# Interpolated rows fetched by indirect transfers, and query tiles moved beside the scores, in one fused kernel

### Which function is being tuned?

```python
# x: (4, 512, 512) f32, cond: (4, 512) f32
ix = (cond + 1.0) * 0.5 * 511                 # one position for each of 512 output columns
x0 = floor(ix); w1 = ix - x0; w0 = 1.0 - w1
u = w0 * x[b][:, clip(x0)] + w1 * x[b][:, clip(x0 + 1)]
q, k, v = bitlinear(u, wq), bitlinear(u, wk), bitlinear(u, wv)   # u @ (sign(w) * mean|w|).T
x = x + bitlinear(causal_attention(q, k, v), wo)                 # 32 query heads, 8 kv heads, width 16
x = x + expert_layer(gru_scan(cond, x))       # 512 steps in sequence, then top-2 of 16 experts
return x
```

### What was edited?

The four row positions of each partition are computed once for all batches. For every batch eight indirect transfers on GpSimd's queue then fetch the lower and the upper row of `xT` for each of four tiles of 128 output rows. ScalarE multiplies each by its share (`u_portion`), one addition makes the interpolated tile (`u_whole`, on VectorE for batch 0 and on GpSimd later), and it is split into halves as before. The hat weights and the 64 matmuls are gone. Of batch 0's eight query tiles two are computed ahead of the scores and six beside them; their splits stand between VectorE's row maxima, as does the sum over wo. `QUOTA` is new for the first three batches. With `interpolate` gone, the generator `beside_scores` begins with `out_product` for batches 1 to 3.

```diff
         NP = 2 * NG
-        QUOTA = ([4, 4, 5, 6] * 8, [4, 5, 6, 7] * 8, [4, 5, 6, 7] * 8,
+        EARLY_Q = 2
+        SPLIT_AT = {3: 2, 5: 3, 7: 4, 11: 5, 13: 6, 15: 7}
+        QUOTA = ([6] * 8 + [1, 0, 0, 0, 0] + [4, 4, 4, 5] * 4 + [5] * 3, [4] * 8 + [3, 3, 4, 4] * 6, [4] * 8 + [3, 3, 4, 4] * 6,
                  [0] * 2 + [8] * 4 + [0] * 4 + [6] * 22)
...
-        SCALES_AT = next(g for g in range(QT * ST) if sum(QUOTA[0][:g + 1]) > 4 * KT * KT)
+        SCALES_AT = next(g for g in range(QT * ST) if sum(QUOTA[0][:g + 1]) > (QT - EARLY_Q) * 2 * KT)
...
+            sp.dma_start(pos[:], a["cond"]).then_inc(pos_in, 16)
+            sp.dma_start(rowbase[:], a["rowbase"]).then_inc(pos_in, 16)
             sp.dma_start(cst[:], a["cst"]).then_inc(cst_in, 16)
...
+            def fetch_lines(b):
+                need(pool, u_lo, b * KT)
+                for k in range(KT):
+                    for x in range(2):
+                        nc.gpsimd.indirect_dma_start(out=lines[:, x, k], out_offset=None, in_=a["xT"],
+                                                     in_offset=bass.IndirectOffsetOnAxis(ap=near[:, x, b * KT + k:b * KT + k + 1], axis=0)).then_inc(
+                                                         lines_in[k], 16)
 
...
+            pool.wait_ge(near_ready, 2)
+            fetch_lines(0)
+            fetch_lines(1)
+
+            def u_whole(b):
+                for n in range(KT):
+                    pool.wait_ge(u_part, KT + 2 * ((b - 1) * KT + n + 1))
+                    nc.gpsimd.tensor_tensor(lines[:, 0, n], lines[:, 0, n], lines[:, 1, n], ALU.add).then_inc(u_sum, 1)
 
             def u_low(b):
                 for n in range(KT):
-                    pool.wait_ge(u_cp, (b - 1) * KT + n + 1)
-                    nc.gpsimd.tensor_tensor(pairU[:, 1, n], parts[:, n], pairU[:, 0, n], ALU.subtract).then_inc(u_lo, 1)
+                    pool.wait_ge(u_hi, b * KT + n + 1)
+                    nc.gpsimd.tensor_tensor(pairU[:, 1, n], lines[:, 0, n], pairU[:, 0, n], ALU.subtract).then_inc(u_lo, 1)
 
...
-                if b + 2 < B:
-                    next_grid(b + 2)
                 if b + 1 < B:
+                    u_whole(b + 1)
                     u_low(b + 1)
                     piece_low(PER_STAGE * b + 1)
+                if b + 2 < B:
+                    fetch_lines(b + 2)
                 if b:
                     x2(b - 1)
-                if b + 2 < B:
-                    x_low(b + 2)
                 if b + 1 < B:
...
+            def u_portion(b, x, n):
+                act.wait_ge(lines_in[n], 32 * (b + 1))
+                act.wait_ge(near_ready, 2)
+                share = (share0, share1)[x]
+                nc.scalar.activation(lines[:, x, n], lines[:, x, n], ACT.Identity, scale=share[:, b * KT + n:b * KT + n + 1]).then_inc(u_part, 1)
+
+            def u_high(b, n):
+                act.wait_ge(u_sum, b * KT + n + 1)
+                nc.scalar.copy(pairU[:, 0, n], lines[:, 0, n]).then_inc(u_hi, 1)
+
+            def u_portions(b):
                 for n in range(KT):
-                    act.wait_ge(u_done, b * KT + n + 1)
-                    nc.scalar.copy(pairU[:, 0, n], ps[:, 6 + n % 2, :]).then_inc(u_hi, 1)
-                    hat_part(b + 1, n)
...
-            def u_parts(b):
-                for n in range(KT):
-                    act.wait_ge(u_done, b * KT + n + 1)
-                    nc.scalar.copy(pairU[:, 0, n], ps[:, 6 + n % 2, :]).then_inc(u_hi, 1)
-                    nc.scalar.copy(parts[:, n], ps[:, 6 + n % 2, :]).then_inc(u_cp, 1)
...
             def o_parts(b):
                 for n in range(KT):
-                    if b >= 0:
-                        act.wait_ge(o_done, b * KT + n + 1)
-                        act.wait_ge(cs_ready, 1)
-                        nc.scalar.activation(parts[:, 4 + n], ps[:, 6 + n % 2, :], ACT.Identity, scale=cs[:, 1:2]).then_inc(o_cp, 1)
-                    next_hat(b + 3, n)
+                    act.wait_ge(o_done, b * KT + n + 1)
+                    act.wait_ge(cs_ready, 1)
+                    nc.scalar.activation(parts[:, 4 + n], ps[:, 6 + n % 2, :], ACT.Identity, scale=cs[:, 1:2]).then_inc(o_cp, 1)
 
...
             k_and_v(0)
-            hat_end(1)
-            hat_high(1)
-            x_high(1)
-            q_twice(0)
+            q_twice(0, EARLY_Q)
             sign(sgo[:].rearrange("p (k t) d -> p k (t d)", k=KT), st_wo, wo_in)
+            u_portions(1)
+            q_twice(EARLY_Q, QT)
             act.wait_ge(summed, 3)
             for b in range(B):
+                if b and b + 1 < B:
+                    u_portions(b + 1)
                 if b + 1 < B:
...
                 act.wait_ge(q_done, (b + 1) * QT)
                 need(act, pv_done, b * NG)
...
+                    for n in range(KT):
+                        u_high(b + 1, n)
                     piece_high(PER_STAGE * b + 1)
-                if b + 2 < B:
-                    x_high(b + 2)
-                o_parts(b - 1)
+                if b:
+                    o_parts(b - 1)
                 if b + 1 < B:
                     kv_parts(b + 1)
                     q_parts(b + 1)
...
+            def u_whole(n):
+                dve.wait_ge(u_part, n + 1)
+                dve.wait_ge(lines_in[n], 32)
+                nc.vector.scalar_tensor_tensor(out=lines[:, 0, n], in0=lines[:, 0, n], scalar=share0[:, n:n + 1], in1=lines[:, 1, n],
+                                               op0=ALU.mult, op1=ALU.add).then_inc(u_sum, 1)
+
+            def u_low(n):
+                dve.wait_ge(u_hi, n + 1)
+                nc.vector.tensor_tensor(pairU[:, 1, n], lines[:, 0, n], pairU[:, 0, n], ALU.subtract).then_inc(u_lo, 1)
...
-            nc.vector.tensor_copy(pairX[:, 0], x2T[:, :, 0, :]).then_inc(x_hi, 1)
-            dve.wait_ge(x_hi, 1)
-            nc.vector.tensor_tensor(pairX[:, 1], x2T[:, :, 0, :], pairX[:, 0], ALU.subtract).then_inc(x_lo, 1)
-            dve.wait_ge(hat_hi, 1)
-            nc.vector.tensor_tensor(pairW[:, 1], dist[:], pairW[:, 0], ALU.subtract).then_inc(hat_lo, 1)
+            dve.wait_ge(pos_in, 32)
+            link(nc.vector.tensor_scalar(pos[:], pos[:], 1.0, 0.5, ALU.add, ALU.mult))
+            link(nc.vector.tensor_scalar(pos[:], pos[:], float(D - 1), 0.0, ALU.mult, ALU.max))
+            link(nc.vector.tensor_scalar(pos[:], pos[:], float(D - 1), None, ALU.min))
+            link(nc.vector.tensor_copy(near[:, 0], pos[:]))
+            link(nc.vector.tensor_copy(low_row[:], near[:, 0]))
+            link(nc.vector.tensor_tensor(above[:], low_row[:], pos[:], ALU.is_gt))
+            link(nc.vector.tensor_tensor(low_row[:], low_row[:], above[:], ALU.subtract))
+            link(nc.vector.tensor_scalar(low_row[:], low_row[:], float(D - 2), None, ALU.min))
+            link(nc.vector.tensor_tensor(share1[:], pos[:], low_row[:], ALU.subtract))
+            link(nc.vector.tensor_tensor(low_row[:], low_row[:], rowbase[:], ALU.add))
+            link(nc.vector.tensor_copy(near[:, 0], low_row[:]))
+            nc.vector.tensor_scalar(near[:, 1], low_row[:], 1.0, None, ALU.add).then_inc(near_ready, 1)
...
-                u_low(0, n)
-                if n == 1:
-                    weigh(st_wq, sums[:, 0:1], wq_in)
+                u_whole(n)
+                if n:
+                    u_low(n - 1)
+            u_low(KT - 1)
+            weigh(st_wq, sums[:, 0:1], wq_in)
             for n in range(2):
                 k_low(0, n)
-            weigh(st_wo, sums[:, 3:7], wo_in)
-            for n in range(QT):
+            for n in range(EARLY_Q):
                 q_split(0, n)
             dve.wait_ge(const_in, 5 * 16)
...
                     dve.wait_ge(s_full, b * 2 * NP + i + 1)
                     nc.vector.tensor_reduce(mx[:, st, h0:h0 + 2], pair(b * 2 * NP + i)[:, :, 0:(st + 1) * P], AX.X,
                                             ALU.max).then_inc(max_done, 1)
+                    if b == 0 and i == 0:
+                        weigh(st_wo, sums[:, 3:7], wo_in)
+                    if b == 0 and i in SPLIT_AT:
+                        q_split(0, SPLIT_AT[i])
                     if b == 0 and i == 2 * SCALES_AT + 1:
...
-            def interpolate(b):
-                pe.wait_ge(x_lo, b + 1)
-                pe.wait_ge(hat_lo, b + 1)
-                for n in range(KT):
...
-                                mm = pe.matmul(out, pairW[:, w, k, n * P:(n + 1) * P], pairX[:, x, k],
-                                               start=(k + w + x == 0), stop=(k == KT - 1 and w + x == 2), skip_group_check=True)
-                                if k == KT - 1 and w + x == 2:
-                                    mm.then_inc(u_done, 1)
-                                yield
 
...
             def beside_scores(b):
-                if b + 1 < B:
-                    yield from interpolate(b + 1)
                 if b:
                     yield from out_product(b - 1)
                 else:
```

(101 more changed lines are left out.)

69 lines of the change are left out of this document (9 added, 60 removed).

### Where does the old version spend its time?

One profiled execution on the slowest core, in us unless ns is written; L12 is line 12 of the kernel. 1 busy time (PEld: TensorE's weight loads), 2 busy tenths in 40 slices (PEclk: granted clock), 3 DMA queues, 4 the chain that ended last, 5 costly groups with the idle time before them and its releaser, 6 DMA issues.

```text
span 2460.7 us, 127028 instructions
## 1 busy us (share of the span) xinstructions
PE 2066.2 (84%) x55683; PEld 1426.4 (58%) x55900; DVE 1717.0 (70%) x6182; ACT 956.1 (39%) x3041; POOL 536.5 (22%) x1297
## 2 busy tenths in 40 slices
PE   7788898787999997459799994578999998999895
PEld 3334343435777776446677764456667766767563
DVE  5747484834777767678788888678778888878432
ACT  5374737172333332223344442223344443444342
POOL 2405030102111111111211423112112423114202
PEclk9899999898999999999999999989999999999998
DMA  4101000006011110200355553000445544445695
GB/s 172 60 3 36 3 19 3 2 3 221 20 34 38 43 43 27 101 4 4 105 175 169 170 172 92 5 21 29 126 163 177 173 139 129 152 168 172 210 313 182
DMA packets 109353, 238.36 MB, mean 97 GB/s; under 512 B 13952, under 2 KB 32896, under 8 KB 108672
## 3 DMA queue, kind: packets, MB, share of 16 engines
q1 hardware_dynamic: 96960, 182.25, 21.9%
q0 software_dynamic: 11840, 47.98, 6.2%
HBM read 170.93 MB, written 59.24 MB: 94 GB/s over the span
## 4 chain that ended last, share of the span: by engine, by line
PE 41%; DVE 23%; issue 6%; ACT 3%; POOL 1%; DMA 1%; DVEq 0%; POOLq 0%; SPq 0%; ACTq 0%
PE ps L1579 12%; PE ps L1612 11%; PE ps L1585 10%; DVE turn L1415 5%; PE ps L1653 4%; DVE ur L1418 3%; PE ps L1632 3%; DVE hst L1437 3%; ACT z L1311 3%; DVE turn L1420 2%; DVE hst L1440 2%; DVE parts_h L1432 2%; DVE uz L1426 2%; PE ps L1672 2%; DVE hnew L1438 1%
## 5 line engine op out<-in xcount | busy, mean ns | idle before, releaser
L1585 PE MATMUL ps<-whh,hst 128*8 128x128 f16 x32768 | 571.4, 221 | 14.8 <-issue 14.5
L1585 PEld LDWEIGHTS ps<-whh,hst 128*8 128x8 f16 x32768 | 514.3, 89 | 39.7 <-issue 19.1
L1579 PE MATMUL ps<-whh,hst 128*8 128x256 f16 x8192 | 317.5, 276 | 234.5 <-DVE hst L1440 226.5
L1309 ACT ACTIVATE keep_r<-ur 128x16 f32<-128x16 f32 x512 | 118.3, 231 | 864.9 <-DVE ur L1418 864.9
L1210 POOL COPY hb<-hst 128x32 f16<-128x32 f16 x512 | 174.0, 340 | 1269.9 <-DVE hst L1440 1268.1
L1415 DVE STREAM_TRANSPOSE turn<-ps 128x256 f32<-128x256 f32 x512 | 230.8, 451 | 224.4 <-PE ps L1579 222.0
L1579 PEld LDWEIGHTS ps<-whh,hst 128*8 128x8 f16 x8192 | 155.6, 86 | 399.6 <-DVE hst L1440 370.5
L1612 PE MATMUL ps<-bulk,xT 128*128 128x352 bf16 x1472 | 250.8, 316 | 1.8 <-ACT xT L1334 1.2
L529 DVE TENSOR_REDUCE mx<-ps 128x2 f32<-128x256 f32 (+3 forms) x256 | 196.4, 818 | 33.9 <-PE ps L717 33.5
L434 ACT ACTIVATE stage<-ps,cs 128x1024 f32<-128x1024 f32 (+3 forms) x256 | 186.5, 790 | 72.2 <-PE ps L740 63.7
L1311 ACT ACTIVATE z<-uz 128x16 f32<-128x16 f32 x512 | 110.6, 216 | 196.7 <-DVE uz L1426 196.7
(11 more groups left out here) (196 smaller groups left out, 3060.9 us busy)
## 6 DMA issues: line engine op xcount, KB each, us to landing
bulk<-in_experts SPq DMA_DIRECT2D x144, 352.0 KB, 5.1
bulk<-in_experts SPq DMA_DIRECT2D x72, 384.0 KB, 4.3
taken<-rows_in SPq DMA_DIRECT2D x92, 256.0 KB
rows_out<-yt SPq DMA_DIRECT2D x92, 256.0 KB, 2.6
rows_in<-taken SPq DMA_DIRECT2D x50, 256.0 KB, 3.4
gi_scratch<-bulk SPq DMA_DIRECT2D x72, 128.0 KB, 1.7
spare<-gi_scratch SPq DMA_DIRECT2D x36, 128.0 KB, 2.8
gi<-gi_scratch SPq DMA_DIRECT2D x36, 128.0 KB
```

The source lines that it names most:

```text
L1579: mm = pe.matmul(ps[j * COLS:j * COLS + 2 * B, bank, 0:2 * P], state, whh[:, :, k, at:at + P], start=(k == 0), stop=(k == KT - 1), skip_gr ...
L1585: mm = pe.matmul(ps[j * COLS:j * COLS + 2 * B, bank, 0:P], state, whh[:, s, k, at:at + P], start=(k + s == 0), stop=(k == KT - 1 and s == ...
```

### How fast was the old version?

| what | value |
|---|---|
| median of 3 runs | 2453.12 us (2450.98 to 2455.35) |
| the profiled execution, its own time and its span | 2462.6 us, 2460.7 us |
| busy share: TensorE, VectorE, ScalarE, GpSimd | 84%, 70%, 39%, 22% |
| granted clock of TensorE, mean | 0.975 |
| first matmul, and first score matmul of batch 0 | 14.77 us, 52.37 us |
| first matmul of batch 0's heads stage | 117.61 us |
| last exponential of batch 0 issued at, lasting | 179.17 us, 0.84 us for two |
| the 2 MB load of wo, from issue to landing | 13.1 us |
| first row maxima of batch 1 | 183.48 us |

### What was expected?

The prediction took VectorE's row maxima to bound the scores stages. Batch 0's gain of 4.5 us and 10.5 us lost in batches 1 and 2 summed to +6 us, giving 2459 us, range 2443 to 2471.

### Faster or slower?

Slower: a run takes 0.9% more time than it did.

The changed kernel took 2476.61 us (2472.14 to 2478.87) against 2453.13 us: 23.5 us slower, ratio 1.009 (95% interval 1.0076 to 1.0104). The forecast was 2459 us with a range of 2443 to 2471, so the direction held and the size did not.

What follows compares the result with a forecast made beforehand.

Steps and rivals of the forecast that it cites:

- 8.1 us of idle time: Scores stage before the change: VectorE's 64 row maxima busy 49.1 us, waiting 8.1 us for score tiles.
- the output product's third tile waits until about 200 us: Batches 1 and 2: its bank waits for ScalarE's chain, about 20 us after 179.9; TensorE arrives near 190 us.
- VectorE starves about 10 us: Scores stages of batches 1 and 2: TensorE's bank wait holds the next scores, leaving VectorE without work about 10 us.
- some 5 us of the 8.1 us of idle time go: Batches 1 and 2: 64 matmuls leave TensorE, but VectorE bounds, so only some 5 us of its idle can go.
- each of the two stages loses about 5 us net: Scores stages of batches 1 and 2: about 10 us of starvation against some 5 us of idle removed.
- batch 0 begins its scores 15 us earlier and keeps 4.5 us: Prologue and batch 0: scores begin some 15 us earlier; moved work and waits leave about 4.5 us of gain.
- The moved sums and splits: Beside batch 0's scores: wo sum costs VectorE 4.41 us, six query splits 0.69 each, together 8.5 us.
- The wait at the third query tile: Batch 0's scores stage: a wait of about 3 us behind the eight share passes.
- the one of 6 us at batch 1's keys: Beside batch 0's scores: about 6 us where batch 1's keys wait for the chain of split, addition and halves.
- The forecast's other way: Batch 0 keeps 15 us less 8.5; batches 1 and 2 starvation equals removed idle: about 2446 us; chance faster 0.30.

### Why the kernel became slower, and the prediction too small

The main cause: with the interpolation matmuls gone, the output product of the previous batch became the first work that TensorE meets beside the scores of batches 1 and 2, and ScalarE was not ready to empty its PSUM banks. TensorE runs in order, so it held the next scores, and VectorE, whose 49.1 us of row maxima make up most of each of these stages, stood 7.8 us in batch 1 and 8.5 us in batch 2 in that one gap. With nothing changed but the place of ScalarE's four copies in its program, the kernel took 2463.0 us instead of 2476.6, and the two stages shrank from 66.4 and 67.7 us to 60.1 and 61.1. The remaining part came back when 64 matmuls that nobody reads stood where the interpolation had been, with the old number in each group, which delays the output product and also fills TensorE: 2453.4 us, stages of 57.8 and 58.1 us. The removed work had cost next to nothing as it stood, and its place in the order was needed.

Step by step.

- The forecast let VectorE bound the scores stages, so that removing 64 TensorE matmuls a batch gains at most part of 8.1 us of idle time. That holds. With 64 unread matmuls in their place the kernel is level with the old one, so the work cost little. It did not cost nothing: where the clock was full, VectorE waited about 0.5 us in four groups without the interpolation and 1.15 us with it.
- The forecast that the output product's third tile waits until about 200 us and VectorE starves about 10 us is right in mechanism. TensorE went on at 198.7 us, and the gap was 7.8 us.
- The forecast that some 5 us of the 8.1 us of idle time go and nothing else is added, so that each of the two stages loses about 5 us net, is the step that failed. They lost 9.2 and 10.8 us, and VectorE's idle time came to 17.3 and 18.6 us. Outside the one gap batch 1 was to keep some 3 us of idle time and had 9.5 us. Two things make up the difference. First, 3.7 us stood ahead of the second and third groups, where the kernel before had 0.8 us, and the forecast had no such wait: TensorE, without the interpolation to do, waited 2.75 us for VectorE's last split of the batch before, and then ran at about half the clock (0.51), four matmuls taking 1.89 us instead of 1.04. Second, the groups besides these and the one behind the gap kept 5.9 us, where the kernel before had 6.9 us, so there 1 us went and not 5. In one stretch of 14 us, in which TensorE had mostly scores and short matmuls, the clock was 0.63, and VectorE waited 0.54 to 0.65 us five times. The forecast treated TensorE as having the same speed with less to do; the granted clock of the two stages fell from 1.00 to 0.83 and 0.80. The Trainium skill, TensorE: Matmul & The Clock Gate, section HAM oscillation — how this bites in real kernels, says that waits inside a loop can put the array back to the lower clock again and again, and advises a loop order that keeps it at the higher one. The trace agrees, with 1.89 us against 1.04 us for the same four matmuls.
- The forecast that batch 0 begins its scores 15 us earlier and keeps 4.5 us was mis-sized. It began 13.0 us earlier, as the last row landed at 22 us and the first key matmul moved only from 32.13 to 28.27 us, and it kept 0.1 us at the start of its heads stage (117.04 against 117.13 us). The moved sums and splits cost 8.5 us as priced. The wait at the third query tile was 2.0 us and not 3, and the one of 6 us at batch 1's keys did not come. But those terms, taken from 15 us, leave a loss of 2.5 us and no gain of 4.5: some 7 us of idle time were silently taken to go. Instead VectorE waited 10.5 us for score tiles where it had waited 7.4. Two one-element products in the chain of scales took 3.27 and 1.00 us against 0.16. That the two heads stages begin level owes something to chance: the negated maxima behind the stage took 0.82 us where the kernel before needed 3.43. With the six query tiles and the sum put back ahead of the scores the kernel took 2477.0 us, so that half of the change is worth nothing, and is not what made it slower.
- The forecast's other way, a faster kernel because batch 0 keeps 6.5 us and the starvation only equals the removed idle time, did not come.

What stays open: how the 9.6 us between the kernel with ScalarE's copies moved and the one with 64 unread matmuls divide between the clock and the order. The waits of batch 1 give a part of the answer. With the copies moved, 5.5 of VectorE's 11.0 us stand in three waits, 2.16 and 1.56 us at the start and 1.77 us at the keys, where TensorE waited for GpSimd; in the kernel with the unread matmuls none of its 8.7 us is a wait over 0.6 us. So order has a share in it. With TensorE kept busy by 10 unread matmuls before the first wait, the two waits at the start came to 1.2 us together instead of 3.7, so about 2.4 us of them were the lower clock. Filler inside both waits left the kernel at 2477.6 us, since it ran out 2.8 us before the long wait ended and the wait itself stayed. Also open is the heads stage of batch 1, 67.4 us after the change and 65.2 us before.

### What carries over to other kernels?

Before taking work from an engine that is not the bottleneck, look at what it stood in front of: in an in-order program the next item moves up, and if its buffer is freed by another engine's late step, the whole queue stops there. When such work is removed, move the consumer's step forward too. Price small matmuls on a thinly loaded TensorE at both of its rates, taken from rows before and after a gap.

### What did the runs show of the hardware?

- TensorE's granted clock in the scores stages of batches 1 and 2 was 1.00 with 64 matmuls of interpolation beside the scores, 0.80 to 0.83 without them, and 0.97 with 64 unread ones in their place. It was 0.68 over a stage of batch 0 in which 12 of the 32 groups had only scores. After gaps of 2.75 and 6.25 us four 512-column matmuls took 1.89 us, and 1.04 us once it had been busy again; these are its 1.2 and 2.4 GHz levels.
- A one-element VectorE product of two SBUF inputs took 3.27 us instead of 0.16 while GpSimd ran a 4.05 us subtraction, and ended 0.02 us after it. The Trainium skill, SBUF — State Buffer, section SBUF: two separate sides, states that VectorE with two SBUF inputs and a GpSimd operation that reads SBUF exclude each other for a whole instruction; the trace agrees. In the kernel before, a VectorE pass of one SBUF input to 16-bit output took 3.43 us instead of 0.43 beside a GpSimd subtraction of 4.05 us.
- One indirect transfer of 256 KB occupied GpSimd's queue for 0.95 us with 0.30 us before the next, so eight of them kept GpSimd from other work for 10 us a batch.
